# Scores before energies, norms by ScalarE square roots, and a later load of the last weights, in an eight-core decoder layer

### What is the reference?

```python
def attention(x):                       # 16 heads, two softmax maps each, D = 8
    q, k, v = heads(x @ Wq.T) * D ** -0.5, heads(x @ Wk.T), heads(x @ Wv.T)
    a = softmax(q @ k.T + causal)
    a = a[:, :, 0] - lam * a[:, :, 1]
    o = a @ v
    o = o * rsqrt(mean(o * o, -1) + 1e-5) * g * (1.0 - LAMBDA_INIT)
    return o.reshape(B, T, E) @ Wo.T

def cross(x, ctx):                      # mixes the 256 features of x
    energy = queries_of(ctx.T) @ keys_of(ctx.T).T
    return x @ softmax(energy).T

def hidden(x):
    return (silu(x @ w_gate.T) * (x @ w_up.T)) @ w_down.T

x = layernorm(x + attention(x))
x = layernorm(x + cross(x, ctx))
x = layernorm(x + hidden(x))
```

### Which lines change?

- TensorE computes the scores of the second quad ahead of the cross-attention energies, and VectorE takes the maxima of heads 4 and 5 ahead of the reduction of the energies. Warm-up matmuls go from 10 to 8.
- `residual_transposed(1)` moves ahead of the last quad's product with the values, which is no longer split around a transposition. The copy of quad 2's product moves from ScalarE to VectorE.
- The squares of quads 0 to 2 go to GpSimd; quads 2 and 3 are summed, rooted (ScalarE `Sqrt`, then VectorE reciprocal) and normalised together. Two dummy activations switch ScalarE's function ahead of use, a third one for the last root.
- The gate products of the first four blocks run by halves of `u_tr`, all of them ahead of `tokens_mixed`; `heads_transposed(1)` goes ahead of `output_projection(0)`.
- The scale of the last layer norm is a ScalarE root and a VectorE reciprocal in place of two GpSimd operations.
- The load of `wd` waits for the first normalised quad.

```diff
--- before.py
+++ after.py
@@ -30,7 +30,7 @@
 SEEN = 3 * P
 
 COMBINE_STEPS = 5
-WARM_UP = 10
+WARM_UP = 8
 LAMBDA_INIT = 0.8 - 0.6 * math.exp(-0.3 * 12)
 SCALING = D ** -0.5
 EPS = 1e-5
@@ -100,6 +100,8 @@
         o_sq = sb("o_sq", [P, QUADS, 4, DV + 1])
         ss = sb("ss", [P, QUADS, 4])
         rms = sb("rms", [P, QUADS, 4])
+        roots = sb("roots", [P, 2, 4])
+        root_2 = sb("root_2", [P, 1])
         o_tok = sb("o_tok", [P, E])
         o_tr = sb("o_tr", [P, EB, OWN])
 
@@ -122,7 +124,6 @@
         var_1 = sb("var_1", [P, 1])
         eps_1 = sb("eps_1", [P, 1])
         rstd_1 = sb("rstd_1", [P, 1])
-        var_2 = sb("var_2", [P, 1])
         rstd_2 = sb("rstd_2", [P, 1])
         diagonal, row_scale = (sb(n, [P, OWN]) for n in ("diagonal", "row_scale"))
 
@@ -160,6 +161,7 @@
         gate_ready, up_ready, scale_done, tanh_done, gates_done, h_done, down_done = (
             sem(n) for n in "gate_ready up_ready scale_done tanh_done gates_done h_done down_done".split())
         var_2_ready, rstd_2_ready, x3_done = sem("var_2_ready"), sem("rstd_2_ready"), sem("x3_done")
+        last_ss, last_roots, eps_1_ready, root_2_ready = (sem(n) for n in "last_ss last_roots eps_1_ready root_2_ready".split())
         dve_step, pool_step = sem("dve_step"), sem("pool_step")
 
         block = ctx.enter_context(nc.Block())
@@ -200,6 +202,7 @@
             load(x_tok[:], x, "x_tok")
             load(wg_sb[:], wgT, "wg")
             load(wu_sb[:], wuT, "wu")
+            sp.wait_ge(o_ready, 1)
             load(wd_sb[:], wdT, "wd")
             sp.wait_ge(x3_done, 1)
             sp.dma_start(out, x3[:]).then_inc(stored, 16)
@@ -227,6 +230,11 @@
                 at = K_LIMITS + 2 * j
                 nc.gpsimd.tensor_scalar(k_m[:, 1, j], k_raw[:], small[:, at:at + 1], small[:, at + 1:at + 2],
                                         ALU.max, ALU.min).then_inc(k_masked, 1)
+
+            def squares(quad):
+                by_head = o_q[:, quad].rearrange("p (h c) -> p h c", c=DV)
+                pool.wait_ge(combined[quad], 3)
+                nc.gpsimd.tensor_tensor(o_sq[:, quad, :, 0:DV], by_head, by_head, ALU.mult).then_inc(combined[quad], 1)
 
             def inverse_norms(quad):
                 pool.wait_ge(combined[quad], COMBINE_STEPS)
@@ -270,14 +278,14 @@
                 nc.gpsimd.tensor_scalar(mix[:, j], attn_xT[:, j], a_mean[:, j:j + 1], 0.0, ALU.subtract, ALU.add).then_inc(mix_ready, 1)
 
             pool.wait_ge(power_made, 1)
-            for quad in range(QUADS):
-                inverse_norms(quad)
+            squares(0)
+            squares(1)
+            inverse_norms(0)
+            inverse_norms(1)
+            squares(2)
             pool.wait_ge(var_ready, 1)
             nc.gpsimd.tensor_tensor(rstd_1[:], var_1[:], half_power[:, 0:1], ALU.pow).then_inc(rstd_1_ready, 1)
-            link(nc.gpsimd.tensor_scalar(eps_1[:], var_1[:], EPS, 0.0, ALU.mult, ALU.add))
-            pool.wait_ge(var_2_ready, 1)
-            link(nc.gpsimd.tensor_tensor(var_2[:], mv[:, 2, 1:2], eps_1[:], ALU.add))
-            nc.gpsimd.tensor_tensor(rstd_2[:], var_2[:], half_power[:, 0:1], ALU.pow).then_inc(rstd_2_ready, 1)
+            nc.gpsimd.tensor_scalar(eps_1[:], var_1[:], EPS, 0.0, ALU.mult, ALU.add).then_inc(eps_1_ready, 1)
 
         @block.scalar
         def _(act):
@@ -362,19 +370,26 @@
             prob_exp(2, 0)
             prob_exp(3, 1)
             prob_exp(3, 0)
-            pv_copy(2)
             pv_copy(3)
+            nc.scalar.activation(first_exp[:], nc.const_aps.tensor(0.0, [P, 1], F32), ACT.Sqrt)
             mixed_copy(0)
             heads_out(0)
+            act.wait_ge(last_ss, 1)
+            nc.scalar.activation(roots[:], ss[:, 2:4], ACT.Sqrt).then_inc(last_roots, 1)
             mixed_copy(1)
             heads_out(1)
             act.wait_ge(uT_ready, 1)
             nc.scalar.activation(u_tr[:, 0], uT_banks[0][:, 0:OWN], ACT.Copy).then_inc(uT0_out, 1)
+            nc.scalar.activation(first_exp[:], nc.const_aps.tensor(0.0, [P, 1], F32), ACT.Tanh)
             act.wait_ge(row_scale_ready, 1)
             nc.scalar.activation(row_scale[:], scale_bank[:, 0:OWN], ACT.Copy).then_inc(row_scale_out, 1)
             for half in range(2):
                 act.wait_ge(scale_done, half + 1)
                 nc.scalar.activation(th[:, 4 * half:4 * half + 4], scaled[:, 4 * half:4 * half + 4], ACT.Tanh).then_inc(tanh_done, 1)
+            nc.scalar.activation(first_exp[:], nc.const_aps.tensor(0.0, [P, 1], F32), ACT.Sqrt)
+            act.wait_ge(eps_1_ready, 1)
+            act.wait_ge(var_2_ready, 1)
+            nc.scalar.activation(root_2[:], mv[:, 2, 1:2], ACT.Sqrt, bias=eps_1[:]).then_inc(root_2_ready, 1)
 
         @block.tensor
         def _(pe):
@@ -534,19 +549,17 @@
                     mm = nc.tensor.transpose(mT_banks[quad][:, blk(a)], maxima[:, quad, a], ident[:])
                 mm.then_inc(mT_ready, 1)
 
-            def times_v(quad, blocks=range(TB)):
+            def times_v(quad):
                 pe.wait_ge(exp_done, 2 * quad + 2)
                 pe.wait_ge(s_max, 7 if quad < 2 else PAIRS)
                 if quad == 1:
                     pe.wait_ge(aT_out, TB)
                 pe.wait_ge(v_out, 1)
-                if 0 in blocks:
-                    for r in range(4):
-                        add(s_bank[tile(r), quad, 0:2 * P], v_sb[:, 0, 4 * quad + r], prob[:, quad, r, 0:2 * P], start=True)
-                if 1 in blocks:
-                    for r in range(4):
-                        mm = add(s_bank[tile(r), quad, P:2 * P], v_sb[:, 1, 4 * quad + r], prob[:, quad, r, 2 * P:SEEN], stop=True)
-                    mm.then_inc(pv_ready, 1)
+                for r in range(4):
+                    add(s_bank[tile(r), quad, 0:2 * P], v_sb[:, 0, 4 * quad + r], prob[:, quad, r, 0:2 * P], start=True)
+                for r in range(4):
+                    mm = add(s_bank[tile(r), quad, P:2 * P], v_sb[:, 1, 4 * quad + r], prob[:, quad, r, 2 * P:SEEN], stop=True)
+                mm.then_inc(pv_ready, 1)
 
             def pv_transposed(quad):
                 pe.wait_ge(pv_out[quad], 1)
@@ -572,16 +585,17 @@
                 mm.then_inc(mixed_ready, 1)
 
             def residual_transposed(m):
-                pe.wait_ge(exp_done, 2 * QUADS)
                 pe.wait_ge(x_own_out, 1)
                 pe.wait_ge(mix_ready, TB)
-                if m == 1:
+                if m == 0:
+                    pe.wait_ge(exp_done, 2 * QUADS)
+                else:
                     pe.wait_ge(combined[0], 2)
                 for n in range(EB):
                     add(uT_banks[m][:, 0:OWN], mix[:, n, blk(m)], x_own_sb[:, n], start=(n == 0))
 
             def heads_transposed(e):
-                pe.wait_ge(o_ready, 2 * e + 2)
+                pe.wait_ge(o_ready, 2 + e)
                 nc.tensor.transpose(oT_bank[:, blk(e)], o_tok[:, blk(e)], ident[:]).then_inc(oT_ready, 1)
 
             def heads_mixed(e):
@@ -606,11 +620,14 @@
                 pe.wait_ge(oT_out, e + 1)
                 add(y_bank[:, 0:E], o_tr[:, e], wo_sb[:, e], start=(e == 0), stop=(e == EB - 1)).then_inc(y_ready, 1)
 
+            def hidden_part(w, bank, f, e):
+                return add(bank[:, blk(f % 4)], w[:, e, blk(f)], u_tr[:, e], start=(f % 4 == 0 and e == 0), stop=(e == EB - 1))
+
             def hidden(w, bank, blocks):
 
                 for f in blocks:
                     for e in range(EB):
-                        mm = add(bank[:, blk(f % 4)], w[:, e, blk(f)], u_tr[:, e], start=(f % 4 == 0 and e == 0), stop=(e == EB - 1))
+                        mm = hidden_part(w, bank, f, e)
                 return mm
 
             def row_scales():
@@ -633,8 +650,8 @@
             project_context(1)
             project_queries(1)
             project_keys(1)
+            scores(1)
             energy()
-            scores(1)
             maxima_transposed(0)
             project_values(0)
             project_values(1)
@@ -653,26 +670,28 @@
             transposed(3)
             pv_transposed(1)
             times_v(2)
-            times_v(3, [0])
+            residual_transposed(1)
+            times_v(3)
             pv_transposed(2)
-            times_v(3, [1])
             residual_transposed(0)
             pv_transposed(3)
-            residual_transposed(1)
             weights_mixed(0)
             heads_transposed(0)
             weights_mixed(1)
             heads_mixed(0)
+            heads_transposed(1)
             output_projection(0)
-            heads_transposed(1)
             heads_mixed(1)
             output_projection(1)
+            pe.wait_ge(loaded["wg"], 16)
             pe.wait_ge(uT0_out, 1)
+            for f in range(4):
+                hidden_part(wg_sb, gate_banks[0], f, 0)
             pe.wait_ge(uT1_out, 1)
-            pe.wait_ge(loaded["wg"], 16)
-            hidden(wg_sb, gate_banks[0], range(2))
+            for f in range(4):
```

(50 more changed lines are left out.)

### What did one profiled run look like?

How to read it: one execution, slowest core, us unless ns; L and a number is a source line. 1 busy time by engine, 2 the same in 40 slices (tenths; PEclk the granted TensorE clock), 3 DMA queues, 4 the chain that set the end, 5 groups by cost and what they waited for, 6 DMA issues and landing times.

```text
span 51.2 us, 1116 instructions; the slowest of 8 cores (49.1 to 51.2 us)
## 1 busy us (share of the span) xinstructions
PE 42.5 (83%) x402; PEld 31.6 (62%) x402; DVE 27.7 (54%) x126; ACT 16.1 (31%) x36; POOL 20.9 (41%) x37
## 2 busy tenths in 40 slices
PE   4999944999999598898996999979999999995000
PEld 2334731985875566674563498847999999882000
DVE  0001580974897889916388498206462699703230
ACT  4703120171019565969029131722000290000000
POOL 3971065039999794049408707700024000000500
PEclk9999999999999999999999999999999999999975
DMA  0381399218979899995100000000000000000002
GB/s 0 55 324 49 64 269 359 76 21 216 347 186 331 282 301 301 320 397 250 51 0 0 0 0 0 0 0 0 13 0 0 0 0 0 0 0 0 0 4 98
DMA packets 1876, 5.52 MB, mean 108 GB/s; under 512 B 208, under 2 KB 720, under 8 KB 1488
## 3 DMA queue, kind: packets, MB, share of 16 engines
q1 hardware_dynamic: 1872, 5.46, 34.6%
HBM read 5.33 MB, written 0.13 MB: 107 GB/s over the span
## 4 chain that ended last, share of the span: by engine, by line
PE 63%; DMA 16%; DVE 6%; ACT 5%; issue 3%; POOLq 1%; POOL 0%
PE t_bank L382 38%; PE s_bank L382 21%; DMA context<-context_in 8%; DMA queries<-queries_in 7%; ACT prob L322 5%; PE s_bank L555 2%; DVE masked L714 2%; POOLq L46 1%; DVE x L856 1%; DVE stats L853 1%; DVE q_m L723 1%; PE s_bank L534 1%; PE t_bank L534 1%; ACT o_tr L344 1%; DVE maxima L714 1%
## 5 line engine op out<-in xcount | busy, mean ns | idle before, releaser
L714 DVE CUSTOM_DVE_ANT_0 masked<-s_bank,context 128x128 bf16<-128x128 f32 (+1 forms) x32 | 9.5, 354 | 2.2 <-DMA context<-context_in 1.3
L322 ACT ACTIVATE prob<-t_bank 128x768 f32<-128x768 f32 x8 | 6.2, 810 | 4.5 <-PE t_bank L382 4.5
L382 PE MATMUL s_bank<-k_m,q_m 32*128 32x128 f32 (+1 forms) x64 | 5.5, 344 | 1.6 <-DVE k_m L703 0.7
L223 POOL TENSOR_SCALAR q_m<-q_raw,keys 128x128 f32<-128x128 f32 x6 | 4.7, 785 | 4.4 <-ACT q_raw L290 4.4
L233 POOL TENSOR_TENSOR rms<-ss,half_power 128x4 f32<-128x4 f32 x4 | 4.1, 1018 | 4.1 <-DVE ss L749 4.1
L382 PE MATMUL t_bank<-q_m,k_m 32*128 32x256 f32 (+1 forms) x64 | 5.4, 347 | 0.2 <-ACT prob L322 0.2
L382 PEld LDWEIGHTS s_bank<-k_m,q_m 32*128 32x128 f32 x64 | 3.2, 185 | 3.2 <-issue 1.1
L627 PE MATMUL s_bank<-const-bfloat16-1.0 128*128 128x512 bf16 x10 | 4.4, 625 | 0.8 <-PEq L927 0.8
L382 PEld LDWEIGHTS t_bank<-q_m,k_m 32*128 32x128 f32 x64 | 4.2, 184 | 0.7 <-DVE q_m L723 0.4
L382 PE MATMUL s_bank<-prob,v_sb 128*32 128x256 f32 (+1 forms) x64 | 3.8, 333 | 0.7 <-ACT prob L322 0.4
L279 POOL TENSOR_TENSOR var<-mv,eps 128x1 f32<-128x1 f32 x1 | 0.2, 189 | 8.6 <-DVE mv L854 8.6
(11 more groups left out here) (115 smaller groups left out, 84.2 us busy)
## 6 DMA issues: line engine op xcount, KB each, us to landing
wg_sb<-wgT SPq DMA_DIRECT2D x1, 1024.0 KB, 8.4
wu_sb<-wuT SPq DMA_DIRECT2D x1, 1024.0 KB, 12.7
wd_sb<-wdT SPq DMA_DIRECT2D x1, 1024.0 KB, 14.6
queries<-queries_in SPq DMA_DIRECT2D x1, 384.0 KB, 3.7
context<-context_in SPq DMA_DIRECT2D x1, 320.0 KB, 4.3
second<-second_in SPq DMA_DIRECT2D x1, 256.0 KB, 4.6
values<-values_in SPq DMA_DIRECT2D x1, 256.0 KB, 4.8
wo_by_out<-woN SPq DMA_DIRECT2D x1, 256.0 KB, 4.0
```

Source lines behind the costliest of these rows:

```text
L223: nc.gpsimd.tensor_scalar(q_m[:, half, j, :, m], q_raw[:, half].rearrange("p (a t) -> p a t", a=TB), low, high, ALU.max, ALU.min).then_inc ...
L322: nc.scalar.activation(prob[:, quad, heads], t_bank[:, heads, 0:SEEN], ACT.Exp, scale=SCALING).then_inc(exp_done, 1)
L382: return nc.tensor.matmul(out_ap, lhsT, rhs, start=start, stop=stop, skip_group_check=True)
L714: ins = nc.vector.tensor_tensor_reduce(masked[:, r, cols], s_bank[:, r, cols], mask, 1.0, LOWEST, ALU.add, ALU.max, maxima[:, quad, late, ...
```

### How fast was the old version?

| what | value |
| --- | --- |
| device time, median of 3 runs | 52.75 us (52.49 to 52.83) |
| device time of the profiled execution | 52.99 us |
| its span, slowest core (core 1) | 51.2 us |
| spans of the 8 cores | 49.1 to 51.2 us |
| TensorE busy | 42.5 us, 83% |
| VectorE busy | 27.7 us, 54% |
| ScalarE busy | 16.1 us, 31% |
| GpSimd busy | 20.9 us, 41% |
| granted TensorE clock, first and last profile slices left out | full |
| busy TensorE in the stretch 8.80 to 16.00 us | 7.16 of 7.20 us |
| ScalarE exponential of 2 columns (`lam_e`) | 0.20 us |
| VectorE reciprocal of 2 columns (`erec`) | 0.16 us |
| VectorE `u_tr` copy | starts 34.89 us, takes 0.29 us |
| `wd_sb` load, 1 MB | issued at 11.69 us, 14.6 us to landing |

### What was predicted before the run?

The prediction took the kernel as bound mostly by TensorE at full clock, so only its waits or the tail could pay. Early +0.1, middle +0.1 and tail -0.5 gave -0.3 us, so 52.4 us (52.0 to 52.85 us, 8 times in 10).

### Faster or slower?

Run time went down by 1.4%.

The changed kernel takes 51.95 us (median of 4 runs, 51.83 to 52.13), the kernel before 52.62 us beside it (52.28 to 52.83). The ratio is 0.9864 with a 95% interval of 0.9819 to 0.991: 1.4% faster. The likeliest case was 52.4 us and the range began at 52.0 us. The sum had forecast -0.3 us; -0.7 us came. The medians are of all runs, while the ratios leave out runs in which a die was slower at a lower granted clock, or which took over 1.5% longer than the same kernel's fastest.

What follows compares the result with a forecast made beforehand.

Steps and rivals of the forecast that it cites:

- The likeliest case: Whole kernel: 52.4 us, with 52.0 to 52.85 us 8 times in 10; within 1% had chance 0.58.
- The sum: Whole kernel: +0.1 us early, +0.1 us in the middle, -0.5 us at the tail, together -0.3 us.
- the late load: Load of the last weights: issued near 29 us, landing well before use at 43 us; no term in the sum.
- The early part: Context landing through second scores and energies: second scores wait for head 3's maximum, fewer warm-ups bring nothing; +0.1 us.
- The middle: Last values to row scales: heads 0.37 us and gate products 0.5 us earlier, eaten by waiting for the diagonal; +0.1 us.
- the 0.43 us of the wait: Last quad's values: TensorE waited 0.43 us on the exponential; the own-token half was to fill it.
- The wait for the diagonal: At the row scales: mixed tokens behind eight more matmul passes (0.89 us) make TensorE wait about 0.6 us.
- The tail: Last layer norm: 1.01 us between variance and the last operation becomes about 0.5 us; -0.5 us.
- The slower case: Chain of heads: ScalarE function switches, over 1 us each, cost the middle 1.3 us: 53.5 us; slower by over 1%: 0.11.

### Why was the prediction wrong?

**The main cause.** Most of the 0.7 us is the end of a stall of TensorE on the slowest cores, which the prediction had no term for. In the kernel before, four of eight cores stop for 0.36 or 0.64 us in the products with the values, behind the 18th of 32 weight loads. The time is that of the slowest core, and the slowest core of the trace was one of them. From the context matmuls to the last operation the free cores took 39.0 us, the stalled ones 39.4 and 39.65 us, all cores of the changed kernel 38.7 to 38.9 us. Between the slowest cores of the two traces (39.65 and 38.76 us) the stall is 0.64 of 0.89 us. So what was weighed brought only 0.1 to 0.3 us and the stall the rest. With nothing but the load of the last weights held back, the kernel before fell by 0.7% (52.46 us beside 52.93 us), and its largest stall from 0.64 us to 0.09 us. The forecast of -0.3 us stands near those 0.1 to 0.3 us partly by luck, as the terms of the sum were off both ways.

**What the stall is.** All signs are that TensorE waits for its next instructions. With 8 in place of 10 warm-ups it stopped two weight loads later in the work, so at the same count of instructions. In nine traces a core stalled exactly when one 0.02 MB instruction packet started some 12.4 us or more after its context matmuls (17 of 72 cores). The trace doesn't name the packet's engine. That it is TensorE's rests on this match, and on a later packet of the same queue, which on every core starts when TensorE is at the same place in its program (647 to 664 of 800 or 804 instructions begun). Why TensorE still stops when the packet landed about 1 us or more before is open. The Trainium skill describes such a mechanism ("Runtime: NRT & Kernel Launch", section "Instruction fetch mechanics"): instruction memories are refilled in 16 KiB blocks through a DMA queue that the engine's sequencer drives, and the cost of a block's boundary is "mostly hidden". If the stall is such a boundary, it cost 0.08 to 0.64 us on 17 of 72 cores here, and nothing that shows on the others.

**What ended it.** Two parts of the change do, each without the other. Holding the load of the last weights back makes the packet earlier (11.6 to 13.1 us after the context became 9.9 to 12.7 us). So does the order of scores ahead of energies: with the early load, the changed kernel took 52.05 us, had its packet at 10.4 to 11.6 us and no stall, and with the energies put first again at 12.2 to 13.0 us and a stall on six cores. Why that order makes the packet earlier was not settled; a request for it that is made sooner, ahead of more of the 3 MB of weights, would fit, but was only argued.

**The step that failed: no term for the stall.** The prediction weighed only waits of TensorE that another engine ends, took its other work as unchanged, and had nothing in its sum for this stall. It gave the late load no gain, and the scores ahead of the energies a cost of 0.1 us, where each of the two ends a stall of about 0.6 us on the slowest cores. Of the late load it asked only whether the weights land before they are used. They do (on the slowest core issued at 29.1 us, 5.8 us to landing, used from 42.7 us). It did not ask what the load shared the DMA engines with while it ran early. The mark was in the trace of before: 0.51 us in front of a weight load, ended by "issue", on core 1 and not on core 0.

**The early part: direction right, size off.** The second scores ahead of the energies were to cost 0.1 us, and cost 0.22 us where the context came late and 0.37 us where TensorE took it up right behind the first scores. Counted from the context matmuls, the scores began 0.27 us later on core 7, the slowest of the changed kernel, than the energies had on core 1, the slowest before. The sum had only counted the end of head 3's maximum, which the second scores wait for, not the hand-over to TensorE behind it (from 11.25 to 11.40 us on core 7), nor that VectorE begins its maxima only when the first scores are done.

**The middle: the gain under-sized, the loss about right.** The last values in the new order saved TensorE 0.73 us, not the 0.43 us of the wait. The rest lies in the product itself (0.93 us in two parts before, 0.79 us whole) and in the two transpositions behind it (0.15 us less together, from start to next start). But 0.39 us of that turned into a new wait for the norm; with the old order alone put back, the kernel took 52.24 us, 0.3 us more. Counted from the value projection and against a free core, the second transposed heads came 0.66 us earlier and the first gate product 0.77 us (forecast 0.37 and 0.5 us). The wait for the diagonal, which the mixed tokens behind eight more matmuls bring, was forecast at 0.6 us. TensorE stood idle for 0.47 us, and the way from gate products to row scales grew by 0.60 us. With the gate products in the old order the kernel took 51.43 us, 0.5 us less than with the new. The way from the row scales to the last statistics grew by 0.07 us besides, which the sum had not. The middle thus gave 0.1 us where it was to cost 0.1 us.

**The tail: right, somewhat too large.** ScalarE's root and VectorE's reciprocal in place of two GpSimd operations were to save 0.5 us and saved 0.38 us. The root of one column took 0.30 us, not 0.20 us.

**The slower case did not come.** It had ScalarE's changes of function land in the chain of heads, for over 1 us each. They stood in idle time. The Trainium skill ("ScalarE: Activation LUTs", section "What ACT_TABLE_LOAD costs") gives 1.28 us for the load and 1.38 us for a drain. The load agrees; a drain does not show, as the copy ended at 29.23 us and the next activation began at 30.54 us:

```profile
28.84 0.39 ACT L340 ACTIVATE pv_sb<-s_bank 128x256 f32<-128x256 f32 x1 [1.11 <-PE s_bank L397]
...
29.25 1.28 ACT L374 ACT_TABLE_LOAD   x1
...
30.54 0.20 ACT L374 ACTIVATE first_exp<-const-float32-0.0 128x1 f32<-128x1 f32 x1
```

### What carries over to other kernels?

Compare the cores with each other before costing a change: a stretch that takes 0.4 or 0.6 us more on some cores, with "issue" as its only cause, is a term of its own, and the slowest core carries it. A load that is needed late is not free early: here holding it back also let the instruction packet start sooner, and with nothing else changed the kernel took 0.7% less. And when work is put ahead of the start of a long chain between engines, price the chain against what is left behind it: eight matmul passes ahead of the mixed tokens left TensorE nothing to do for 0.47 us.

### What did the runs show of the hardware?

An instruction packet of 0.02 MB took 0.88 us at best and up to 1.53 us beside the weights. The stalls came in steps, 0.08, 0.36 and 0.63 us, and hardly between. With two warm-up matmuls fewer the first projection started at 3.8 to 4.4 us in the changed kernel, instead of 4.2 to 5.0 us before. On the slowest core this moved nothing behind it: the context matmuls began at 8.86 us instead of 8.84 us, as there TensorE waited for the context. On five cores of the changed kernel TensorE did not wait for it.
